# Routing tables of a mixture-of-experts layer: one multiply moves from VectorE to GpSimd

### What is the reference?

```python
top_vals, top_idx = jax.lax.top_k(logits, 2)
w = jnp.sum(mult[:, :, None] * (sel[:, :, None] == jnp.arange(E)[None, None, :]), axis=1)
h = jax.nn.silu(jnp.einsum('th,ehf->etf', x, w1)) * jnp.einsum('th,ehf->etf', x, w3)
out = jnp.einsum('etf,efh,te->th', h, w2, w)
...
x = x + 0.5 * _L0_ffn_ref(_layernorm(x, axis=-1), ...)
x = x + _L0_attn_ref(_layernorm(x, axis=-1), ...)
x = x + 0.5 * _L0_ffn_ref(_layernorm(x, axis=-1), ...)
...
```

### What was edited?

The multiply of `TILEX` with the token numbers is issued by GpSimd instead of VectorE, part by part, after the compare of the same part. TensorE waits for the row tables of VectorE and for the multiplied tables of GpSimd. Sizes and data types stay the same.

```diff
+                tiles_numbered = sem(n + "tiles_numbered")
...
                             nc.vector.tensor_tensor(
                                 ROW1[:, some], LOWH[:, some].unsqueeze(2).broadcast_to(by_row),
                                 COUNT[:].unsqueeze(1).broadcast_to(by_row), ALU.is_equal).then_inc(rows_ready, 1)
-                            dve.wait_ge(tiles_ready, q + 1)
-                            nc.vector.tensor_tensor(TILEX[:, some], TILEX[:, some],
-                                                    NUMBERH[:, some].unsqueeze(2).broadcast_to(by_tile),
-                                                    ALU.mult).then_inc(rows_ready, 1)
...
+                    @block.gpsimd
+                    def _(pool):
+                        if k == 0:
+                            pool.wait_ge(counts_ready, 2)
+                        for q in range(PARTS):
+                            some = slice(q * TPART, (q + 1) * TPART)
+                            pool.wait_ge(tiles_ready, q + 1)
+                            nc.gpsimd.tensor_tensor(TILEX[:, some], TILEX[:, some],
+                                                    NUMBERH[:, some].unsqueeze(2).broadcast_to([P, TPART, SLOT_TILES, 2]),
+                                                    ALU.mult).then_inc(tiles_numbered, 1)
...
                             if t % TPART == 0:
-                                pe.wait_ge(rows_ready, 2 * (t // TPART + 1))
+                                pe.wait_ge(rows_ready, t // TPART + 1)
+                                pe.wait_ge(tiles_numbered, t // TPART + 1)
```

### Where does the old version spend its time?

One profiled execution on the slowest core, in us unless ns is written; L12 is line 12 of the kernel. 1 busy time (PEld: TensorE's weight loads), 2 busy tenths in 40 slices (PEclk: granted clock), 3 DMA queues, 4 the chain that ended last, 5 costly groups with the idle time before them and its releaser, 6 DMA issues. The chain is left out here.

```text
span 1188.2 us, 20483 instructions
## 1 busy us (share of the span) xinstructions
PE 977.9 (82%) x6620; PEld 732.8 (62%) x6620; DVE 690.8 (58%) x1522; ACT 719.1 (61%) x1302; POOL 446.3 (38%) x950
## 2 busy tenths in 40 slices
PE   4469999992777752899999746889999999899986
PEld 4369999980333441899999624455555555555555
DVE  7954333332789858343333256767667666676636
ACT  2257777752668851677777363455656566575575
POOL 0057777772133210777777501121331403111111
PEclk9999999995889965899999958999999999999998
DMA  9312211123011000111212144435254342433202
GB/s 293 109 36 53 52 52 52 52 52 98 18 28 53 19 27 1 50 52 52 53 52 52 43 142 109 130 97 152 70 147 114 86 124 77 132 110 107 80 2 71
DMA packets 83095, 92.02 MB, mean 77 GB/s; under 512 B 20336, under 2 KB 53744, under 8 KB 82928
## 3 DMA queue, kind: packets, MB, share of 16 engines
q1 hardware_dynamic: 71928, 68.39, 20.0%
q0 software_dynamic: 9984, 20.47, 6.8%
q10 hardware_dynamic: 1080, 1.87, 0.5%
HBM read 61.05 MB, written 30.67 MB: 77 GB/s over the span
## 5 line engine op out<-in xcount | busy, mean ns | idle before, releaser
L1616 ACT ACTIVATE a_PT<-a_scoret 128x512 f32<-128x512 f32 x320 | 185.3, 602 | 157.2 <-PE a_scoret L1800 119.1
L596 DVE TENSOR_TENSOR m_H<-m_up,m_G 128x512 f32<-128x512 f32 x156 | 107.9, 692 | 204.9 <-PE m_up L702 139.6
L1398 DVE TENSOR_REDUCE a_RAW<-a_score 128x4 f32<-128x1024 f32 x128 | 155.0, 1215 | 97.2 <-PE a_score L1790 62.6
L577 POOL DMA_INDIRECT m_XB<-xs_scratch,m_TOKEN x156 | 151.7, 972 | 156.9 <-POOLq L340 110.0
L565 POOL DMA_INDIRECT ys_scratch<-m_Y,m_PLACE x156 | 154.4, 990 | 54.3 <-issue 44.9
L1787 PE MATMUL a_score<-a_KPAD,a_Q 128*128 128x512 f32 x320 | 147.1, 466 | 12.1 <-DMA a_KPAD<-qk_scratch 9.7
L1800 PE MATMUL a_scoret<-a_QPAD,a_K 128*128 128x512 f32 x320 | 150.7, 472 | 4.7 <-ACT a_PT L1616 2.7
L719 PE MATMUL m_yp<-W,m_H 128*128 x1248 | 152.2, 275 | 1.9 <-DVE m_H L596 1.9
L719 PEld LDWEIGHTS m_yp<-W,m_H 128*128 128x128 f32 x1248 | 146.3, 192 | 2.2 <-issue 2.2
L194 POOL TENSOR_TENSOR a_ln_m<-a_ln_ST 128x4 f32<-128x4 f32 x20 | 4.4, 221 | 355.9 <-DVE a_ln_ST L163 355.9
L661 ACT ACTIVATE m_WC<-WHI 128x1024 fp32r x78 | 82.7, 1061 | 33.3 <-PE m_up L702 32.5
(11 more groups left out here) (357 smaller groups left out, 2075.3 us busy)
## 6 DMA issues: line engine op xcount, KB each, us to landing
c_GB<-ys_scratch SPq DMA_DIRECT2D x32, 256.0 KB, 3.4
a_Q<-qk_scratch SPq DMA_DIRECT2D x32, 256.0 KB
a_K<-qk_scratch SPq DMA_DIRECT2D x31, 256.0 KB
qk_scratch<-a_HI SPq DMA_DIRECT2D x28, 256.0 KB, 3.4
a_KPAD<-qk_scratch SPq DMA_DIRECT2D x126, 48.0 KB
a_QPAD<-qk_scratch SPq DMA_DIRECT2D x124, 48.0 KB
WLO<-in_w_dram SPq DMA_DIRECT2D x2, 2048.0 KB, 12.9
qk_scratch<-a_LO SPq DMA_DIRECT2D x14, 256.0 KB, 3.7
```

The lines of the kernel that those rows point to most:

```text
L577: nc.gpsimd.indirect_dma_start(XB[:, i % IN, t, :], None, XS, bass.IndirectOffsetOnAxis(ap=TOKEN[:, at:at + 1], axis=0)).then_inc(rows_in[ ...
L596: nc.vector.tensor_tensor(H[:, i % 2, half, :], up[half][:], G[:, half, :], ALU.mult).then_inc(h_ready, 1)
L1398: nc.vector.tensor_reduce(out.rearrange("p o j -> p (o j)"), read, axis=AX.XY, op=ALU.max).then_inc(max_done, 1)
L1616: nc.scalar.activation(PT[:, s % 2, u, :], scoret[u % 2][:], ACT.Exp, scale=SCALE).then_inc(exp_done, 1)
```

### What were the times without the change?

| | before |
|---|---|
| median of 3 runs | 1191.43 us (1187.45 to 1192.49) |
| the profiled execution's own time | 1190.03 us |
| its span | 1188.2 us |
| busy: TensorE, VectorE, ScalarE, GpSimd | 977.9, 690.8, 719.1, 446.3 us |
| GpSimd elementwise operations | small ones only, 128x4 to 128x12 |
| TILEX compare (L437), 128x624 fp16, x16 | median 474 ns |
| TILEX multiply (L445), 128x624 fp16, x16 | median 474 ns |

### What was predicted before the run?

VectorE bounds the routing tables, and GpSimd's multiply takes turns with its compares: 1.01 + 1.13 + 0.06 = 2.20 us a part, 6.4 us more per table, 1191.4 + 12.8 = 1204 us, range 1195 to 1212.

### What happened to the run time?

New time over old: 1.0053, so slower.

| | before | after |
|---|---|---|
| median of 18 runs | 1191.87 us (1187.02 to 1195.32) | 1195.47 us (1193.22 to 1201.54) |
| ratio, after to before | | 1.0053, 95% interval 1.0040 to 1.0067 |
| the profiled execution's own time | 1190.03 us | 1194.81 us |
| its span | 1188.2 us | 1193.0 us |
| first tile compare to the token list (start to start), first and second table | 13.16, 13.15 us | 18.25, 18.24 us |

The kernel became slower by 0.53%, which is 6.3 us (4.8 to 8.0 by the interval). The two stretches that make the tables grew by 5.09 us each, 10.2 us in all; so some 4 us came back elsewhere. The ratio isn't the quotient of the two medians, which lie 3.6 us apart; the means of the same runs lie 5.4 us apart. By each of these the kernel grew by less than its tables.

A forecast was written before the change was run, and what follows sets the result against it.

The forecast's parts named there:

- VectorE paces the tables: Expert routing's one-hot tables, built twice: two compares and a multiply, 1.40 us a part, 11.2 us for eight; TensorE waits.
- GpSimd and VectorE would take turns: Table parts: compares with two SBUF operands and GpSimd's multiply don't run side by side; 2.20 us a part.
- the 0.39 us taken off VectorE: VectorE's multiply in each part; worth at most 3.1 us a table if both engines ran freely.
- The multiply's length: GpSimd's multiply of 624 elements in each part: 0.94 + 0.19 = 1.13 us, from 1.5 ns an element.
- The 4497 ns for 2048 fp32 elements: Skill's figure for GpSimd, as an alternative estimate: 1.37 us for this multiply, about 1208 us for the kernel.
- The handover: Between the engines in each table part: 0.06 us added to 1.01 + 1.13 us, making 2.20 us.
- the kernel grows by all that the tables grow: Whole kernel: 6.4 us more per table, 12.8 us for both, added in full to 1191.4 us.

The follow-up runs named there:

- five kernels with a longer stretch: Changed kernel 1.0053; against before: engines never at once 1.0093, compares' counts in PSUM 1.0059; before plus one extra row compare a part 1.0061, plus three 1.0222.
- the other kernels with a delay: Changed kernel with engines never at once, 1.0093, or compares' counts in PSUM, 1.0059; kernel before with one extra row compare a part, 1.0061, or three, 1.0222.

### Why was the prediction right, and where its size was off?

**That VectorE paces the tables, and that they lie on the path.** This held. VectorE made eight parts in 1.40 us each, with TensorE waiting for each of them, and the token list came after the last. Each of the five kernels with a longer stretch was slower: with 28.9 us more of plain VectorE compares in it the kernel took 26.4 us more (22.9 to 29.9).

**That GpSimd and VectorE would take turns, so that the 0.39 us taken off VectorE is no gain.** This is the main cause of the measured outcome, and it held. A compare that reads two operands from SBUF can't run while GpSimd multiplies: in the changed kernel 14 of the 16 tile compares took 1.50 us where they took 0.47 us, and the multiplies took 1.61 us; a part took 2.03 us instead of 1.40 us. With the compares' second operand moved to PSUM and GpSimd's work unchanged, the multiply took 1.23 us, no compare was stretched, and the part ran at VectorE's own 1.84 us. With the two engines' work put in separate phases the multiply took 1.23 us too. The row that it was read from, an operation of GpSimd on 8 numbers that took 1.16 us beside a VectorE scan of 1.21 us, meant what it was taken to mean.

**The multiply's length.** The estimate, 1.13 us from a growth of 1.5 ns an element between 4 and 12 elements, was close: 1.23 us alone, 1.19 us each in a row. Some of that is luck: the growth was read from 12 ns between means of two and of five operations, and carried to fifty times the size; the same operation on 8 elements took 208 ns, which doesn't lie on that line. The 4497 ns for 2048 fp32 elements ("GPSIMD Engine Reference", "Elementwise — side-by-side cycle accounting" of the Trainium skill) had given an estimate of 1.37 us and 1208 us for the kernel. The trace doesn't agree for these 624 fp16 elements: 1.19 to 1.23 us.

**The handover, put at 0.06 us a part.** This term had the wrong sign. A part was forecast at 2.20 us and took 2.03 us, less than the 1.00 us of the two compares and the 1.19 us of a multiply one after the other. A stretched compare ends 0.34 us after the multiply, though a whole one takes 0.48 us, so the ends and starts overlap by some 0.15 us. With the work behind the last part (a compare that was stretched to 1.50 us), a table grew by 5.09 us instead of 6.4 us, both by 10.2 us instead of 12.8 us.

**That the kernel grows by all that the tables grow.** This is the step that failed; the forecast put what the later stages do at nothing. The tables grew by 10.2 us and the kernel by 6.3 us (4.8 to 8.0). Three stages behind the tables were shorter than before, in two traces of either kernel: the first experts by 0.7 to 1.4 us, the second experts by 0.7 to 1.1 us, the stage in front of the attention by 1.7 to 2.6 us. For the second experts TensorE's clock rose to full speed 4.2 and 5.5 us after their first work instead of 7.2 and 7.3 us, and over eight traces of six kernels the length of this stage followed that time. The rest has no shown cause; the stage from the first attention scores to the end alone differed by 3.7 us between two traces of the kernel before. A plain delay of 28.9 us kept 26.4 us, so what comes back isn't a third of any delay; a few microseconds, a share up to a fifth or none at all fit that run.

In all a growth of 12.8 us was forecast and 6.3 us measured, half as much: the table's length accounts for 2.6 us of the difference and the later stages for 3.9 us. The median, 1195.47 us, is 8.5 us below the forecast of 1204 us and only 0.5 us inside its range of 1195 to 1212 us. That the slowdown is over 0.5%, as forecast, is by a hair and in part luck: it was 0.53%, and the interval begins at 0.40%.

### What carries over to other kernels?

Before a VectorE operation is handed to GpSimd, look at what VectorE does meanwhile. If its operations read two operands from SBUF, the work isn't moved off the path, it is put back into it at nearly GpSimd's length (here 0.39 us of VectorE became about 1.03 us a part). Beside compares with one SBUF operand, and with VectorE idle, the multiply ran unhindered in 1.23 us. A small GpSimd operation that is many times its usual length in the trace of the kernel before can show this in advance (here 1.16 us instead of 0.2). And don't count on a delay of some microseconds in a serial stretch coming out one to one: here 10.2 us became 6.3 us, in part by the time at which TensorE's clock rose. For the other kernels with a delay the growth was 0.5 to 2.5 us below that of their tables, with the whole delay inside each interval.

### What was not expected of the hardware?

- Taking turns cost no time by itself: compares and multiply in turns ran at 2.03 us a part, against 1.00 + 1.19 us when they ran in separate phases.
- A tiny VectorE operation was blocked as long as the large ones. A compare on one partition with 312 elements was held like the others, 1.50 us instead of 0.47 us.
- Slower compares gave the shorter table. With fp32 counts in PSUM the two compares cost 1.84 us a part instead of 1.00 us, and the table still took 16.9 us instead of 18.2 us, because GpSimd's multiply fits under them.
- When TensorE's clock rises again after idle time differs between kernels with the same work: 4.1 to 7.3 us after the second experts' first transpose.
